# Mamba block and two gated MLPs on one core: the skip term's diagonal is added to the attention matrix by GpSimd instead of VectorE

**Trace summary.** One profiled execution on the slowest core, in us unless ns is written; L12 is line 12 of the kernel. 1 busy time (PEld: TensorE's weight loads), 2 busy tenths in 40 slices (PEclk: granted clock), 3 DMA queues, 4 the chain that ended last, 5 costly groups with the idle time before them and its releaser, 6 DMA issues.

```text
span 590.7 us, 6656 instructions
## 1 busy us (share of the span) xinstructions
PE 564.9 (96%) x2452; PEld 448.7 (76%) x2452; DVE 308.4 (52%) x449; ACT 242.4 (41%) x406; POOL 113.6 (19%) x173
## 2 busy tenths in 40 slices
PE   5998998998999999999999999999999999999994
PEld 4886676765788888888888888888888888888883
DVE  3795687679754433443844335338434436543325
ACT  4686766644533332333233324333433333333322
POOL 5479575456210000000200000002000001100002
PEclk7899999899999999999999999999999999999998
DMA  7323211300033223323332232233223223322401
GB/s 264 112 72 103 95 36 37 112 32 18 1 108 94 77 97 108 98 75 95 108 103 71 93 108 82 79 107 105 89 75 107 92 71 106 108 91 73 139 1 72
DMA packets 20049, 51.84 MB, mean 88 GB/s; under 512 B 2864, under 2 KB 2864, under 8 KB 20016
## 3 DMA queue, kind: packets, MB, share of 16 engines
q1 hardware_dynamic: 20016, 51.41, 27.1%
HBM read 49.30 MB, written 2.10 MB: 87 GB/s over the span
## 4 chain that ended last, share of the span: by engine, by line
PE 85%; POOL 7%; issue 3%; DVE 2%; DMA 2%; ACT 1%; SPq 0%; POOLq 0%; ACTq 0%; DVEq 0%
PE bank L432 26%; PE bank L433 26%; PE bank L434 26%; PE bank L439 1%; POOL dv L344 1%; POOL dv L337 1%; PE bank L538 1%; DVE xbc L939 1%; POOL dv L343 1%; PE bank L534 1%; DMA resid<-in_x 1%; PE bank L543 1%; PE bank L524 1%; DMA down_raw<-in_downs 1%; POOL wo_lo L359 0%
## 5 line engine op out<-in xcount | busy, mean ns | idle before, releaser
L432 PE MATMUL bank<-act_hi,pair_hi 128*128 128x512 f32 (+1 forms) x492 | 198.7, 404 | 1.4 <-ACT dt_row L718 1.2
L433 PE MATMUL bank<-act_lo,pair_hi 128*128 128x512 f32 (+1 forms) x492 | 195.3, 397 | 0.0
L434 PE MATMUL bank<-act_hi,pair_lo 128*128 128x512 f32 (+1 forms) x492 | 195.1, 396 | 0.0
L1097 DVE TENSOR_TENSOR att<-bank,decay 128x512 f32<-128x512 f32 x50 | 34.6, 692 | 187.7 <-PE bank L434 161.0
L432 PEld LDWEIGHTS bank<-act_hi,pair_hi 128*128 128x128 f32 x492 | 93.9, 191 | 25.5 <-issue 4.2
L433 PEld LDWEIGHTS bank<-act_lo,pair_hi 128*128 128x128 f32 x492 | 94.0, 191 | 22.5 <-issue 1.1
L434 PEld LDWEIGHTS bank<-act_hi,pair_lo 128*128 128x128 f32 x492 | 93.8, 191 | 22.3
L677 ACT ACTIVATE pair_hi<-pair_raw 128x1024 fp32r<-128x1024 f32 x61 | 64.7, 1061 | 104.7 <-PE bank L434 104.7
L906 DVE TENSOR_TENSOR pair_lo<-pair_raw,pair_hi 128x1024 fp32r<-128x1024 f32 x61 | 77.6, 1272 | 28.1 <-ACT pair_hi L677 26.9
L412 POOL TENSOR_SCALAR rstd<-mv 128x1 f32<-128x1 f32 x16 | 3.6, 224 | 401.6 <-DVE mv L1122 401.3
L854 ACT ACTIVATE decay<-bank 128x512 f32<-128x512 f32 x50 | 30.0, 600 | 104.0 <-PE bank L434 104.0
(11 more groups left out here) (129 smaller groups left out, 637.2 us busy)
## 6 DMA issues: line engine op xcount, KB each, us to landing
pair_raw<-in_pairs SPq DMA_DIRECT2D x62, 512.0 KB, 3.3
down_raw<-in_downs SPq DMA_DIRECT2D x54, 256.0 KB, 2.9
resid<-in_x SPq DMA_DIRECT2D x8, 256.0 KB, 5.5
out<-resid SPq DMA_DIRECT2D x8, 256.0 KB, 2.6
ln_b<-in_ln SPq DMA_DIRECT2D x2, 256.0 KB, 5.4
cw<-in_conv_w SPq DMA_DIRECT2D x1, 12.0 KB, 6.0
cb<-in_conv_b SPq DMA_DIRECT2D x1, 3.0 KB, 5.5
dtb_b<-in_dt_bias SPq DMA_DIRECT2D x1, 2.0 KB, 5.1
```

The costliest lines, as they stand in the source:

```text
L432: pe.matmul(dst, w_hi, m_hi, start=start, stop=False)
L433: pe.matmul(dst, w_hi, m_lo, start=False, stop=False)
L434: return pe.matmul(dst, w_lo, m_hi, start=False, stop=stop)
L1097: dve.tensor_tensor(gated, B_IN[1][:, :], gate_s, ALU.mult).then_inc(g_rdy, 1)
```

**Old kernel.**

| what | value |
|---|---|
| time, median of 3 runs | 590.7 us (589.84 to 590.86) |
| the profiled execution's own time | 592.46 us |
| its span | 590.7 us |
| mean granted TensorE clock | 0.984 |
| TensorE busy | 564.9 us (96%) |
| VectorE busy | 308.4 us (52%) |
| ScalarE busy | 242.4 us (41%) |
| GpSimd busy | 113.6 us (19%) |

**Task.**

```
att = einsum('bchqn,bchkn->bchqk', Cc, Bc) * Ldec     # Ldec = exp(cs_q - cs_k), lower triangle
Yd  = einsum('bchqk,bchkp->bchqp', att, Xc * dtc)
states = einsum('bchq,bchqn,bchqp->bchpn', dec_end, Bc, Xdt)
S   = g * S + states                                  # from chunk to chunk
Yo  = einsum('bchqn,bchpn,bchq->bchqp', Cc, prev, exp(cs))
Y   = Yd + Yo + D[:, None] * xh                       # the skip term
y   = Y * silu(z);  out = y @ w_out.T
```

**Modification.** VectorE's `attention` ends with the product and its signal `att_mul`. GpSimd adds the diagonal in a new function `skip_diagonal`, called after `decays` for the same chunk, and gives the signal `att_d` that TensorE's `mix` waits for. The operands, their shapes and types stay the same.

```diff
+            def skip_diagonal(n):
+                pool.wait_ge(att_mul, n + 1)
+                if n == 0:
+                    pool.wait_ge(diag_rdy, 1)
+                pool.tensor_tensor(att[:, n % 2, :, :], att[:, n % 2, :, :], dskip_diag[:, :, :], ALU.add)\
+                    .then_inc(att_d, 1)
+
             softplus(0)
             tri_times_a(0)
             out_weight_lo(0)
             out_weight_lo(1)
             tri_times_a(1)
             decays(0)
+            skip_diagonal(0)
             out_weight_lo(2)
             out_weight_lo(3)
             for it in range(NCH + 1):
                 if it + 2 < NCH:
                     tri_times_a(it + 2)
                 if it + 1 < NCH:
                     decays(it + 1)
+                    skip_diagonal(it + 1)
                 if it == 1:
                     softplus(1)
...
                 last.then_inc(att_mul, 1)
-                dve.wait_ge(att_mul, n + 1)
-                if n == 0:
-                    dve.wait_ge(diag_rdy, 1)
-                dve.tensor_tensor(att[:, n % 2, :, :], att[:, n % 2, :, :], dskip_diag[:, :, :], ALU.add)\
-                    .then_inc(att_d, 1)
```

**Effect.** Run time went up by 0.59%.

| | before | changed |
|---|---|---|
| time, median | 590.87 us (589.46 to 593.11, 12 runs) | 594.27 us (592.49 to 597.23, 12 runs) |
| ratio to before, 95% interval | | 1.0059 (1.0044 to 1.0074) |
| the profiled execution's own time | 592.46 us | 592.49 us |
| its span | 590.7 us | 590.7 us |
| VectorE busy | 308.4 us | 305.8 us |

The changed kernel is slower by 3.4 us. The two profiled executions don't show this in their spans: the one of before is 1.6 us above its kernel's median, and the one of after is the fastest of its twelve runs. In the trace of after the first decay operand starts at 48.34 us, in that of before at 50.13 us, and no instruction that the change touches has run by then. So the traces are compared by distances inside the stage, from one instruction to the next, and the time by the medians.

The account below looks back on a forecast made before the run. Remaining stages are bound by TensorE; in the state-space stage the add matters only where TensorE waits. A 1.2 us longer first wait less 1.6 us from later waits gives -0.4 us: 590.4 us, range 588.8 to 592.3.

Parts of the forecast that it names:

- its own sum: State-space stage: first long TensorE wait grows by 1.2 us, three later waits save 1.6 us, together -0.4 us.
- the add stands ahead of softplus: Second iteration: GpSimd's 1.29 us add precedes the second half's serial softplus; norm, taps and attention product come about 1.2 us later.
- the taps behind the next attention product would be stretched: VectorE's taps following the attention product read SBUF alone and slow beside GpSimd's add; 0.6 us charged.
- the later waits would give back 1.6 us: TensorE's three later waits before hidden-state transposes shrink by 0.6, 0.3 and 0.7 us as VectorE loses the add.
- VectorE's gate and state update aren't stretched beside GpSimd's add: Gate and state update after the attention product read a PSUM bank, so GpSimd's add beside them adds no time.

**Why the prediction was wrong.**

The forecast was 590.4 us and no measurable change (its own sum, 590.7 less 0.4, gives 590.3 us); the kernel takes 594.3 us, 0.59% more (interval 0.44% to 0.74%). The main cause of the loss is the add of one chunk of eight, the one that GpSimd makes right ahead of the second half's softplus. With this add alone back on VectorE the kernel takes 591.8 us, a ratio of 1.0020 to the kernel before; with this add alone on GpSimd it takes 594.7 us, a ratio of 1.0068. It works in two ways, a longer wait of TensorE and a lower clock behind TensorE's waits, and the forecast had only the first, too small.

- **That the add stands ahead of softplus and delays the norm, the taps, the attention product and the state update that TensorE waits for** was right. The size was off. The add was priced like GpSimd's product `ce` just ahead of it, at 1.29 us, and the delay at 1.2 us. The add took 1.75 us there, with VectorE's taps running beside it (1.28 us where none ran), and VectorE's norm came 1.9 us late.
- **That the taps behind the next attention product would be stretched** was right, by 0.9 us (2.32 to 3.20 us) and not the 0.6 us charged. Less the 0.6 us of the add that left VectorE, TensorE's wait grew by 2.1 us (3.0 to 5.1 us) where 1.2 us was forecast.
- **That the later waits would give back 1.6 us** held. From the first to the fourth of TensorE's transposes of the normed hidden states the changed kernel is 1.5 us shorter. That VectorE's gate and state update aren't stretched beside GpSimd's add held too: 0.67 and 1.10 us, with an operand in PSUM (the memory that the matmuls write), in a chunk where GpSimd's add of 1.28 us ran beside them, against 0.68 and 1.11 us before.
- **Left out: the first iteration.** GpSimd's add for chunk 1 meets the taps ahead of the second half's step-size sum, which take 4.19 us in place of 3.27 us, and TensorE waits 0.8 us for the sum. Every traced kernel with this add on GpSimd has that wait (0.8 to 1.1 us), and none of the others. It wasn't isolated by a run. In two traces with TensorE kept busy in its later waits the changed kernel is 0.9 us longer up to chunk 2, 25.49 us against 24.63 us.
- **Left out: TensorE's clock, which is the step that failed.** The sum counted a microsecond of wait as a microsecond of time, and so put the clock at nothing without a reason. The granted clock between 100 and 110 us was 0.83 before as well, and the page of before shows a slice of a lower clock there, so the spell at 1.2 GHz behind the first wait was there to be read. In the trace of the changed kernel a second spell stood behind the wait ahead of the fourth transposes, and the work from these to the next ones took 9.61 us, against 8.11 us in the same kernel with TensorE kept busy. When idle transposes filled these two waits in both kernels, every spell between 100 and 150 us was gone: the changed kernel fell from 594.3 to 590.3 us, the kernel before from 590.4 to 588.8 us, and the difference was 1.5 us, 0.24%, in place of 3.4 us, 0.59%. For the one add alone it was 0.26% in place of 0.68%. So by the medians the clock makes 1.9 us of the 3.4 us; an estimate from the spread of the single times puts its share between 0.5 and 3.2 us.

With the waits filled, the traces add up to nearly the 1.5 us that is left: 2.1 us more ahead of the first transposes, 1.6 us less from there to the fourth, 0.2 us less from the fourth to the fifth, and 0.9 us more in the first iteration, together 1.2 us. So the mis-sized delay and the first iteration are the smaller part of the loss by the medians, and the clock the larger.

What stays open is which wait is followed by a spell. Before, a wait of 2.62 us ahead of the fourth transposes was followed by none; after, one of 2.25 us was. The price of a spell varies too: the one behind the first wait cost 1.5 and 1.6 us in the traces of the kernel before and of the changed one, 2.5 us in that of the one add alone on GpSimd and 2.7 us in that of the seven others, each against the same kernel with the waits filled. One pair of traces doesn't give the loss: from the first decay operand to the seventh transposes the changed kernel's is 1.8 us longer than that of before, where the medians differ by 3.4 us. Which spells the executions without a trace had isn't known.

Two pages of the Trainium skill bear on this. "SBUF — State Buffer", section "Who interferes with whom", says that a VectorE instruction with two inputs in SBUF contends with a GpSimd instruction that reads SBUF, and that the one issued first makes the other wait. The trace agrees: behind the attention product the first tap ran in 0.67 us, GpSimd's add, begun beside it, took 1.70 us in place of 1.28 us, and the second tap took 1.65 us, where such a tap takes 0.76 us before. "TensorE: Matmul & The Clock Gate", section "Part 1: The HAM clock gate", says that the clock has two levels and goes by how busy the engine has been of late. The traces agree: between 100 and 150 us the granted clock fell only in or behind waits, and with the waits filled it stayed at 1.00.

**What to carry to other kernels.**

An operation moved to an engine with idle time is priced by its place in that engine's queue: by what stands behind it, up to the next wait of the engine that bounds the kernel (here one add of 1.75 us delayed TensorE by 2.1 us). Price it by a row of the same operation beside the same neighbours, not by one that ran alone. Where the bounding engine is TensorE and it waits for some microseconds, read the granted clock behind each such wait before counting a longer wait as only itself; idle transposes in the waits show how much of a loss is clock.

**What the runs showed that was not expected.**

- Filling two of TensorE's waits with idle transposes of the identity made the kernel before itself faster, 588.8 us, a ratio of 0.9972 (0.9954 to 0.9990): the spell at 1.2 GHz behind the first wait cost 1.5 us, and the transposes, in time that TensorE waited anyway, delayed nothing.
- The effects don't add with the clock free. The add of chunk 2 alone on GpSimd costs 4.3 us, the seven others 1.4 us, and all eight 3.4 us, each known to about 1 us.
